# Rotary attention in a language-model tower: score maxima taken per half of the keys for two heads, one transposition of the queries per group of four heads, and a lead of eight slots instead of five

## The edit

A max slot holds the scores of two heads (one pair) against one half of the keys, where it held one head against all keys; its two matmuls thereby read different halves of the partitions. VectorE reduces a slot to two half maxima in a new buffer `mxh`, and after the 32 slots of a quad one more reduction joins the halves and writes the negated maxima into `qa`. The two turns of a quad become one of 16 transposes into a whole slot, which ScalarE copies in one instruction of 2048 columns. `AHEAD` goes from 5 to 8, so the lead is 40 slots. The turn of a quad comes one step before the earlier of the two that it replaces, and ScalarE copies it in the same step, where it copied one step later.

```diff
     VH = HD + 1
-    AHEAD = 5
+    AHEAD = 8
     NP = 12
     NS = 3
     R = 3
...
-    def turn_steps(d):
-
-        return (QSTEPS * d - AHEAD + 1, QSTEPS * d - AHEAD + 2)
+    def turn_step(d):
+
+        return QSTEPS * d - AHEAD + 3
     LAST = y_step(OUTS - 1)
     FIRST = MAXES - LEAD
...
         for d in range(1, QUADS):
-            for j in range(2):
-                if st == turn_steps(d)[j]:
-                    yield "turn", i, 2 * d + j
+            if st == turn_step(d):
+                yield "turn", i, d
         for n in range(OUTS):
             if st == out_step(n):
                 yield "out", i, n
...
         yield "turn", i, 0
-        yield "turn", i, 1
     PLACE = {}
...
         ob = s.sb("ob", [P, 2, GN])
+        mxh = s.sb("mxh", [P, 2, T, FOUR, QH])
         orec = s.sb("orec", [P, 2, GT, FOUR])
         attn = s.sb("attn", [P, T, H, HD])
...
             elif kind == "turn":
-                eng.wait_ge(m["mq_done"], seen(i, PAIRS, k + 1))
+                eng.wait_ge(m["mq_done"], seen(i, QUADS, k + 1))
             elif kind == "out":
                 eng.wait_ge(m["o_done"], seen(i, OUTS, k + 1))
             elif kind == "x":
...
             pool.tensor_tensor(plus[:], plus[:], plus2[:], ALU.add).then_inc(table, 1)
-            pool.wait_ge(m["mturn"], seen(0, PAIRS, PAIRS))
+            pool.wait_ge(m["mturn"], QUADS)
             pool.memset(qa[:, :, :, MX, 0:1], 0.0).then_inc(m["qa_set"], 1)
             for t in range(T):
                 pool.wait_ge(m["sum2_done"], T + t + 1)
...
-            def turned_q(i, p):
-
-                act.wait_ge(m["mturn"], seen(i, PAIRS, p + 1))
-                act.activation(qT[:, pair_place(i, 2 * quad(p // 2) + p % 2), :], slot16(0, "turn", i, p), ACT.Copy).then_inc(m["mq_done"], 1)
+            def turned_q(i, d):
+
+                act.wait_ge(m["mturn"], seen(i, QUADS, d + 1))
+                p = pair_place(i, 2 * quad(d))
+                act.activation(qT[:, p:p + 2, :], slot("turn", i, d)[:].bitcast(F16), ACT.Copy).then_inc(m["mq_done"], 1)
             def copy_out(i, n):
...
                 turned_q(i, 0)
-                turned_q(i, 1)
                 for st in range(LAST + 1):
...
                     for d in range(1, QUADS):
-                        for j in range(2):
-                            if st == turn_steps(d)[j] + 1:
-                                turned_q(i, 2 * d + j)
+                        if st == turn_step(d):
+                            turned_q(i, d)
                     for n in range(OUTS):
                         if st == out_step(n) - 1:
                             copy_out(i, n)
...
-                t, h = u % MU // FOUR, FOUR * quad(u // MU) + u % FOUR
+                d, t, j, half = u // MU, u % MU // FOUR, u // QH % 2, u % QH
                 dve.wait_ge(m["m_done"], seen(i, MAXES, u + 1))
-                dve.tensor_reduce(qa[:, t, h, MX, 0:1], slot("max", i, u)[:], AX.XY, ALU.max, negate=True).then_inc(m["mx_done"], 1)
+                dve.tensor_reduce(mxh[:, d % 2, t, 2 * j:2 * j + 2, half], slot("max", i, u)[:], AX.X, ALU.max).then_inc(m["mx_done"], 1)
+                if u % MU == MU - 1:
+                    dve.wait_ge(m["mx_done"], seen(i, MAXES, u + 1))
+                    dve.tensor_reduce(qa[:, :, FOUR * quad(d):FOUR * (quad(d) + 1), MX, 0], mxh[:, d % 2], AX.X, ALU.max,
+                                      negate=True).then_inc(m["mc_done"], 1)
             def normalise(i, n):
...
                                     dve.wait_ge(m["sT_done"], seen(0, UNITS, UNITS - UNITS // QUADS))
-                                    dve.wait_ge(m["mturn"], seen(0, PAIRS, PAIRS))
+                                    dve.wait_ge(m["mturn"], QUADS)
                                 copy_turned(dve, 1, p - 4)
                     for u in early_maxes(i, st):
                         query_max(1, u)
...
-                t, h = u % MU // FOUR, FOUR * quad(u // MU) + u % FOUR
-                rows = slice(h % 2 * AW, (h % 2 + 1) * AW)
-                p = pair_place(i, h // 2)
+                d, t, j, half = u // MU, u % MU // FOUR, u // QH % 2, u % QH
+                p = pair_place(i, 2 * quad(d) + j)
                 to = slot("max", i, u)
                 wait_slot(pe, "max", i, u)
-                for half in range(QH):
-                    ins = pe.matmul(to[:, half, :], qT[rows, p, t * P:(t + 1) * P], kT[rows, p, half * GN:(half + 1) * GN],
+                for h in range(2):
+                    rows = slice(h * AW, (h + 1) * AW)
+                    ins = pe.matmul(to[:, h, :], qT[rows, p, t * P:(t + 1) * P], kT[rows, p, half * GN:(half + 1) * GN],
                                     start=True, stop=True)
                 ins.then_inc(m["m_done"], 1)
-            def turn_q(i, p):
-
-                pe.wait_ge(m["mx_done"], seen(i, MAXES, (p // 2 + 1) * MU))
-                wait_slot(pe, "turn", i, p)
-                to = slot16(0, "turn", i, p)
-                h = FOUR * quad(p // 2) + 2 * (p % 2)
-                for t in range(T):
-                    ins = pe.transpose(to[:, t * P:(t + 1) * P], qa[:, t, h:h + 2, :, :].rearrange("p h a f -> p (h a f)"), ident16[:])
+            def turn_q(i, d):
+
+                pe.wait_ge(m["mc_done"], seen(i, QUADS, d + 1))
+                wait_slot(pe, "turn", i, d)
+                for j in range(2):
+                    h = FOUR * quad(d) + 2 * j
+                    for t in range(T):
+                        ins = pe.transpose(slot16(j, "turn", i, d)[:, t * P:(t + 1) * P], qa[:, t, h:h + 2, :, :].rearrange("p h a f -> p (h a f)"),
+                                           ident16[:])
                 ins.then_inc(m["mturn"], 1)
             def scores(i, st):
...
                     rows = slice(j * AW, (j + 1) * AW)
-                    if n % (QH * T * FOUR) in (0, 2):
-                        pe.wait_ge(m["mq_done"], seen(i, PAIRS, 2 * d + h // 2 + 1))
+                    if n % (QH * T * FOUR) == 0:
+                        pe.wait_ge(m["mq_done"], seen(i, QUADS, d + 1))
                     if n >= NS:
                         pe.wait_ge(m["exp_done"], seen(i, UNITS, n - NS + 1))
                     elif i:
```

More of the change, by code:

```diff
@@ L757, in rotary_attention @@
                  "v_copied sum2_done rope1 c_done hrs_done add_done scaled rope_done hi_done "
-                 "hdev_done lo_done turn2 kT_done qT_done m_done mx_done mturn mq_done sT_done ka_set qa_set exp_done av_done out_copied o_turned "
+                 "hdev_done mc_done lo_done turn2 kT_done qT_done m_done mx_done mturn mq_done sT_done ka_set qa_set exp_done av_done out_copied o_turned "
                  "rd_done o_done x_turned ahi_done alo_done y_done y_added").split()
```

## What the kernel has to compute

```python
def _L0_attn_ref(x, w_qkv, w_proj, b_proj, q_gamma, q_beta, k_gamma, k_beta):
    B, S, C = x.shape
    H, D = (NUM_HEADS, HEAD_DIM)
    qkv = jnp.einsum('bsc,oc->bso', x, w_qkv).reshape(B, S, 3, H, D)
    q = layer_norm(qkv[:, :, 0], q_gamma, q_beta)
    k = layer_norm(qkv[:, :, 1], k_gamma, k_beta)
    v = qkv[:, :, 2]
    q, k = apply_rope(q, k)
    q = q * D ** (-0.5)
    attn = jax.nn.softmax(jnp.einsum('bqhd,bkhd->bhqk', q, k), axis=-1)
    out = jnp.einsum('bhqk,bkhd->bqhd', attn, v).reshape(B, S, C)
    return jnp.einsum('bsc,oc->bso', out, w_proj) + b_proj
...
    h = _L0_tok_ref(x, ...)
    h = h + _L0_attn_ref(_layernorm(h, axis=-1), ...)
    h = h + _L0_ffn_ref(_layernorm(h, axis=-1), ...)
    h = h + _L1_attn_ref(_layernorm(h, axis=-1), ...)
    h = h + _L1_ffn_ref(_layernorm(h, axis=-1), ...)
```

## Where the time went without the edit

| | before |
|---|---|
| median of 3 runs | 2783.96 us (2782.14 to 2784.81) |
| profiled execution, its own time | 2784.11 us |
| profiled execution, span | 2782.3 us |
| TensorE busy in the span | 2162.9 us (78%) |
| VectorE busy in the span | 1575.7 us (57%) |
| ScalarE busy in the span | 1327.9 us (48%) |
| the 256 reductions of the max slots (VectorE) | 303.8 us busy, 1223 ns each, 67.6 us idle before them |
| the 512 score matmuls of the max slots (TensorE) | 185.8 us busy |
| the 512 exponentials (ScalarE) | 269.5 us busy, 605 ns each, 95.0 us idle before them |
| first max slot to last max slot | 734.2 us to 1193.4 us of the span |

### Its profile

How to read it: one execution, slowest core, us unless ns; L and a number is a source line. 1 busy time by engine, 2 the same in 40 slices (tenths; PEclk the granted TensorE clock), 3 DMA queues, 4 the chain that set the end, 5 groups by cost and what they waited for, 6 DMA issues and landing times. The chain is left out here.

```text
span 2782.3 us, 40782 instructions
## 1 busy us (share of the span) xinstructions
PE 2162.9 (78%) x15418; PEld 1333.2 (48%) x15418; DVE 1575.7 (57%) x2680; ACT 1327.9 (48%) x2252; POOL 333.4 (12%) x368
## 2 busy tenths in 40 slices
PE   2888788893788888882599953665469999999998
PEld 1665556662212322121488842444236656566665
DVE  3556455558878768825377756877453333333332
ACT  1545454442357726771366632544235544444453
POOL 3000000003000500002200024244410000000000
PEclk9999989996679978995799986776569999999999
DMA  4010101300000000001577742000020000000000
GB/s 118 1 37 1 38 1 37 122 1 22 1 1 1 1 1 1 1 1 38 188 237 239 229 133 62 1 1 1 1 62 31 31 2 31 32 31 1 31 1 31
DMA packets 117817, 125.02 MB, mean 45 GB/s; under 512 B 33352, under 2 KB 95246, under 8 KB 117518
## 3 DMA queue, kind: packets, MB, share of 16 engines
q1 hardware_dynamic: 105104, 103.83, 12.2%
q0 software_dynamic: 3840, 10.49, 1.3%
q10 hardware_dynamic: 8704, 8.39, 0.9%
HBM read 99.62 MB, written 23.07 MB: 44 GB/s over the span
## 5 line engine op out<-in xcount | busy, mean ns | idle before, releaser
L1511 ACT ACTIVATE moe_hf<-moe_pH,moe_b 128x512 f32<-128x512 f32 x256 | 174.1, 680 | 360.9 <-PE moe_pH L1642 360.0
L1001 DVE TENSOR_REDUCE attn_qa<-attn_pair 128x1 f16<-128x1024 f32 x256 | 303.8, 1223 | 67.6 <-PE attn_pair L1225 66.8
L904 ACT ACTIVATE attn_arena<-attn_spare 128x512 f32<-128x512 f32 x512 | 269.5, 605 | 95.0 <-PE attn_spare L1252 94.6
L1601 DVE TENSOR_TENSOR moe_hlo<-moe_hf,moe_hhi 128x512 f16<-128x512 f32 x256 | 177.0, 691 | 193.1 <-ACT moe_hhi L1520 191.7
L1658 PE MATMUL moe_pY<-moe_e_hi,moe_hhi 128*128 128x256 f16 x1024 | 279.1, 273 | 0.0
L1661 PE MATMUL moe_pY<-moe_e_hi,moe_hlo 128*128 128x256 f16 x1024 | 279.1, 273 | 0.0
L1660 PE MATMUL moe_pY<-moe_e_lo,moe_hhi 128*128 128x256 f16 x1024 | 279.1, 273 | 0.0
L1640 PE MATMUL moe_pH<-moe_xhi,moe_e_hi 128*128 128x512 f16 x512 | 197.7, 386 | 31.3 <-ACT moe_hf L1511 14.0
L1225 PE MATMUL attn_pair<-attn_kT,attn_qT 64*128 64x512 f16 x512 | 185.8, 455 | 23.6 <-DVE attn_qa L1001 12.8
L1588 DVE SCALAR_TENSOR_TENSOR X<-moe_pY,moe_we,X 128x256 f32<-128x256 f32 x128 | 53.1, 477 | 260.5 <-PE moe_pY L1661 260.5
L1641 PE MATMUL moe_pH<-moe_xlo,moe_e_hi 128*128 128x512 f16 x512 | 197.1, 385 | 0.0
(11 more groups left out here) (395 smaller groups left out, 4915.4 us busy)
## 6 DMA issues: line engine op xcount, KB each, us to landing
moe_up_raw<-in_L_ffn_w_gate_proj SPq DMA_DIRECT2D x32, 512.0 KB, 5.1
moe_up_raw<-in_L_ffn_w_up_proj SPq DMA_DIRECT2D x32, 512.0 KB, 6.5
moe_dn_raw<-in_L_ffn_w_down_proj SPq DMA_DIRECT2D x32, 512.0 KB, 3.8
moe_e_raw<-in_L_ffn_W SPq DMA_DIRECT2D x16, 1024.0 KB
trunk_w_raw<-in_L_tok_w SPq DMA_DIRECT2D x10, 1024.0 KB
rows_x<-trunk_zeros SPq DMA_DIRECT2D x8, 1024.0 KB, 11.1
moe_xr<-rows_x SPq DMA_DIRECT2D x32, 256.0 KB, 6.5
rows_y<-moe_yo ACTq DMA_DIRECT2D x32, 256.0 KB, 6.1
```

The lines of the kernel that those rows point to most:

```text
L904: act.activation(prob[:, n % NP, :], bank[4 + n % NS], ACT.Exp).then_inc(m["exp_done"], 1)
L1001: dve.tensor_reduce(qa[:, t, h, MX, 0:1], slot("max", i, u)[:], AX.XY, ALU.max, negate=True).then_inc(m["mx_done"], 1)
L1511: act.activation(hf[:, f % NH, :], pH[:, f % 2, :], ACT.Relu, scale=1.0 / WS, bias=b1[:, bass.ds(i * 2 + e, 1), f]).then_inc(m["hf_done"], 1)
L1601: dve.tensor_tensor(hlo[:, n, f, :], hf[:, f % NH, :], hhi[:, n, f, :], ALU.subtract).then_inc(m["hlo_done"], 1)
```

## Measured

Faster: a run takes 1.0% less time than it did.

The changed kernel takes 2754.78 us (median of 4 runs, 2753.97 to 2759.26) against 2784.39 us before, measured beside it: a ratio of 0.9897 with a 95% interval of [0.9879, 0.9914], or 29.6 us less. The forecast was 2778 us, between 2765 and 2789: the direction was right, the gain five times as large.

A forecast was written before the change was run, and what follows sets the result against it. The prediction took the cycle to be held by the chain from a score through its exponential to the next score, and the values behind it. Turns -12.4 us plus costs 6.5 made -5.9 us: 2778 us, between 2765 and 2789.

The forecast's parts named there:

- the overlap of the two matmuls of a slot: Max slots in the main loop: scores beside them already overlap with the free half of the partitions; no gain counted.
- the undisturbed cycle: Two main-loop steps with no turn, 2.61 us: expected to stay within 0.05 us.
- The turn: Four turns, two per sequence: one turn loses 2.3 us where a pair lost 5.36, 3.1 less each, -12.4 us.
- The rival that the single turn would lose as much as the pair: ScalarE stands through slot wait, transposes and copy; a turn loses 5.4 us, time 2790 us; slower had chance 0.16.
- the longer lead: Start of the first sequence: three more slots at 1.18 us cost 3.5 us; the second sequence's saving is paid elsewhere.
- the first turns: Start of each sequence: first turn must be copied whole before the first score, 1 us each, +2 us.
- the joining reductions: Eight reductions that join the half maxima, some of them hidden: +1 us.

## Review

### Why the gain was five times what was forecast

The main cause: the change has two sources of gain of about equal size, and the forecast counted one. One turn per quad alone (one transposition of the queries of four heads instead of two), in the kernel before, gives 13.6 us (0.9959 [0.9944, 0.9973]). Half-key slots alone (two heads against one half of the keys, so that the two matmuls of a slot lie in different halves of the partitions and overlap) give 16.8 us (0.9935 [0.9918, 0.9951]). Together at a lead of five they give 28.3 us, and the whole change 29.6 us, 2784.39 to 2754.78 us. In the attention itself, from the first reduction of a max slot to the last copied output of one profiled execution each, it is 10.7 and 16.7 us for the parts and 26.5 us for both, with either lead.

**The step that failed: the overlap of the two matmuls of a slot was taken to be worth nothing.** The forecast read it off the undisturbed cycle (two steps of the main loop with no turn and no output in them), where the max matmuls run beside scores in the other half of the partitions anyway, and counted nothing for it anywhere else. For that cycle it was right: 2.61 us before, 2.60 after. But it is not the whole attention. In the trace of the kernel with half-key slots alone this stretch of the attention is 16.7 us shorter (513.67 to 496.99), and it shows where:

- At an attention output the two scores of a step come together and fill both halves, so the two max matmuls stand alone ahead of the values: 0.60 us before, 0.39 with the overlap. Copy to copy, 16 steps with one output and no turn take 21.55 us instead of 22.21; four such stretches make 2.6 us, the four that also hold an inner pair of turns 2.5 us, and similar ones with other work in them 3.0 us more.
- In the leads (the max slots that run ahead of the first score of a sequence) and for some us behind them the granted clock is at its lower level. From 736 to 778 us of the span it was 0.50 before and 0.52 after the whole change, and TensorE was busy for 36.28 and 21.99 of 42 us. Before, refilling a slot took 1.03 to 1.06 us with up to 0.19 us of wait ahead of it, and the reductions follow each other every 1.18 us; with 0.61 us to refill a slot they follow each other every 1.13 us. With half-key slots alone the first lead and the start behind it are 2.4 us shorter, those of the second sequence 6.1 us: 3.2 ahead of its first score and 2.9 behind it. In the 10 us after that score the granted clock was 0.50 before and 0.75 with half-key slots alone (0.50 to 0.61 in the four kernels whose max matmuls do not overlap, 0.72 to 0.82 in the four where they do), so a part of the 6.1 us may come from an earlier rise of the clock. This was not separated.
- At the four inner pairs of turns themselves it gives nothing: over undisturbed cycles the pairs lose 20.6 us together before and 20.7 with half-key slots.

That the overlap does this, and not the new form of the reduction, is shown by the changed kernel with both heads of a slot in the same half of the partitions: the same reductions, but 2777.17 us, 22 us slower than the changed kernel. About 7 of these are a clash with a score in the same half, 0.21 us at a time, that the kernel before does not have; the other 15 are left to the missing overlap. In its first lead, where nothing clashes, a slot takes 1.18 us as before the change, and not 1.13.

**The turn was sized about right.** The forecast had the pair lose 5.36 us and one turn 2.3, four times, 12.4 us in all. The four inner pairs lost 5.4, 5.7, 4.2 and 5.4 us. In the trace of one turn per quad alone, the four stretches with an inner turn are 109.46 us together before and 95.12 after, 14.3 us less. The mechanism was the one named: with two turns in the changed kernel the second still stood 1.96 us for the copy of the first. (Its pairs lost 3.3 to 4.2 us, so half-key slots and the lead of eight together take off a part of the pair's loss.) The rival that the single turn would lose as much as the pair, 2790 us, did not come: it loses 1.6 to 1.9 us.

**Of the costs, the longer lead was put too high and the first turns too low.** The forecast charged 3.5 us for three slots more in the lead, 2 for the first turns and 1 for the joining reductions. With a lead of five the change takes 2755.18 us, with eight 2754.78. The longer first lead is 3.4 us in the trace, but from the last output of the first sequence to the first of the second it takes 74.02 us with a lead of eight and 77.40 with five: what the first lead pays comes back there. The first turn of a sequence, charged at 1 us, costs more: with one turn per quad alone the first output comes 1.9 us later in the first sequence and, from the last output of the first, 1.6 us later in the second. A joining reduction takes VectorE 0.30 us. In the whole change the first output is copied 74.59 us after the first reduction, where it was 73.26: 1.3 us later, where the forecast charged the first sequence 4.5 (3.5 for the lead, 1 for the turn), since the faster slots pay for part.

**What is open:** some us of the span lie outside the attention, in code that the change leaves alone. From the start of the last copied output to the end it takes 1533.3 us before, 1529.5 after, and between 1525.3 and 1533.1 in the experiments; the first reduction starts at 735.3 us before, at 736.8 after, and between 733.4 and 742.5 in the experiments. Neither follows the edits in any order. The stretch behind the attention is 4.0 us shorter with one turn per quad alone, so its 13.6 us are rather 11 in the attention. It was not followed further.

### What to carry to other kernels

A forecast from the undisturbed cycle holds for that cycle; list also the stretches in which it does not run (fill, outputs, hand-overs, low clock), and ask there what stands alone in the chain. Where two matmuls each use half of the partitions, put them into different halves within one unit of work, so that they overlap wherever no third matmul stands beside them. If that rests on the parity of a lead instead, as with whole-key slots, where the lead sets which half a slot uses beside a late score, a change of the lead by an odd number can cost more than the edit beside it gives: whole-key slots with one turn took 2770.63 us with a lead of five and 2789.35 with eight.

### What the runs showed of the hardware

With nothing else beside them, two matmuls of 64 rows and 512 columns took 0.38 to 0.39 us together in different halves of the partitions and 0.59 to 0.60 in the same half, at a granted clock at the upper level (2.4 GHz); at the lower level (1.2 GHz) it was mostly 0.61 and 1.03 to 1.06 us. The Trainium skill, "TensorE: Matmul & The Clock Gate", section "Part 3: Packing small matmuls — row/col tiling", says that matmuls on different groups of rows run concurrently and that matmuls nevertheless start and end in the order of the program; the trace agrees with the first by these pairs. With the second it does not agree for the starts in different halves, and the trace decides here. In the program of the kernel before, the two max matmuls of a step stand between the second and the third score of a cycle; the trace has the three scores together (x3) and the max matmuls behind:

```profile
816.36 0.60 PE L1252 MATMUL attn_spare<-attn_qT,attn_kT 64*128 64x512 f16 x3
...
816.59 0.59 PE L1225 MATMUL attn_pair<-attn_kT,attn_qT 64*128 64x512 f16 x2
```

The third score uses the half that the max matmuls leave free. Within one half the matmuls stood one behind the other: where a score and two max matmuls lay in the same half, the cycle went from 2.61 to 2.82 us.

Unexpected was how exactly such a clash shows: 0.21 us in each cycle that has it, and none in the next, in the kernel whose slots change halves from one odd step to the next (2.82 and 2.61 us by turns).
